# Second attention of a fused two-layer block: the order of energies, masks, sums and joins

### Which function is being tuned?

```python
xn = _layernorm(x)
q = elu(heads(xn @ Wq.T + bq)); k = elu(heads(xn @ Wk.T + bk))       # 8 heads of 16
u = silu(xn @ Wu.T + bu);       v = heads(silu(xn @ Wv.T + bv))
energy = einsum('bhnd,bhmd->bhnm', q, k) * tril(ones(n, n))
out = einsum('bhnm,bhmd->bhnd', energy, v)                            # no softmax
out = u * rms_norm(out, scale)
out = out @ Wo.T + bo
...
x = x + _L1_attn_ref(xn, ...) + _L1_ffn_ref(xn, ...)
```

### Which lines change?

On TensorE the second half of the energies (with the ranks and the table of tiles) goes from behind the column sums to ahead of them, and u's product goes ahead of the transposes of the sums. On VectorE the mask of the first half goes ahead of the addition of the attention's result; in the steps that join expert rows, the join's first half goes ahead of u's last operation, and the state's mask directly behind that. On ScalarE the copy of the sums goes behind the queries' copy and the second energies' copy. On GpSimd the seventh transfer of a step goes behind the powers (roots and inverse deviations). No instruction is added or removed.

```diff
--- before.py
+++ after.py
@@ -1155,6 +1155,16 @@
                     energies(e, 0)
                 if new:
                     v_of(g)
+                if step in RANKS[1] or step == TABLE[1]:
+
+                    pe.wait_ge(sq_ready, y + 1)
+                    pe.wait_ge(uo_ready, y + 1)
+                if step in RANKS[1]:
+                    ranks(1, RANKS[1][step], ranks_bank(1, step))
+                if step == TABLE[1]:
+                    tile_table(1, 3)
+                if old:
+                    energies(e, 1)
                 if has_sums(1, step):
 
                     pe.wait_ge(kv1_ready, min(g, NG))
@@ -1166,16 +1176,8 @@
                         pe.wait_ge(sq_ready, y + 1)
                         m = by_columns(2, 0, ones[:, 0:NARROW], sq1[:])
                     m.then_inc(sums_done, 1)
-                if step in RANKS[1] or step == TABLE[1]:
-
-                    pe.wait_ge(sq_ready, y + 1)
-                    pe.wait_ge(uo_ready, y + 1)
-                if step in RANKS[1]:
-                    ranks(1, RANKS[1][step], ranks_bank(1, step))
-                if step == TABLE[1]:
-                    tile_table(1, 3)
-                if old:
-                    energies(e, 1)
+                if new:
+                    u_of(g)
                 if has_sums(1, step):
                     pe.wait_ge(sums_here, sums_upto(1, step))
                     if last:
@@ -1183,8 +1185,6 @@
                     if step in LOGITS[1]:
                         sums_to_rows(2, P, len(LOGITS[1][step])).then_inc(logits_done, len(LOGITS[1][step]))
                 if new:
-                    u_of(g)
-
                     if last:
                         pe.wait_ge(tot_here, y + 1)
                     elif g >= 1:
@@ -1762,15 +1762,15 @@
                 new, old, last = 0 <= g < NG, 0 <= e < NG, 0 <= y < NG
                 if new:
                     elu_plus_one(q1_exp, g, 0, e1[0], q1[g % 2], q1_max)
+                if old:
+                    mask_energies(e, 0)
                 if 0 <= x < NG:
                     if with_root(x) is not None:
                         inverse_rms(x)
                     add_attention1(x)
                 route(1, step, 3)
-                if old:
-                    mask_energies(e, 0)
-                    if masked_by_dve(e):
-                        mask_copied(e, 0)
+                if old and masked_by_dve(e):
+                    mask_copied(e, 0)
                 if new:
                     elu_plus_one(k1_exp, g, 1, e1[1], k1, k1_max)
                 route(1, step, 0)
@@ -1782,15 +1782,12 @@
                     mask_energies(e, 1)
                     if masked_by_dve(e):
                         mask_copied(e, 1)
+                for n in STATS[1].get(step, ()):
+                    collect0(n, 0)
                 if new:
                     units1(g)
-                if new and step not in STATS[1]:
                     state1(g)
                 route(1, step, 1)
-                for n in STATS[1].get(step, ()):
-                    collect0(n, 0)
-                if new and step in STATS[1]:
-                    state1(g)
                 for n in STATS[1].get(step, ()):
                     collect0(n, 1)
                     statistics(1, n)
@@ -2131,12 +2128,12 @@
                     copy_energies(e, 0)
                 if new:
                     tanh1(v1_done, g, 0, th1[0], v1_ready, v1_tanh)
-                if has_sums(1, step):
-                    keep_sums(1, step, 0 if last else P, P * (1 + len(LOGITS[1].get(step, ()))))
                 if new:
                     queries1(g)
                 if old:
                     copy_energies(e, 1)
+                if has_sums(1, step):
+                    keep_sums(1, step, 0 if last else P, P * (1 + len(LOGITS[1].get(step, ()))))
                 if last:
                     totals(y)
                 if step in LOGITS[1]:
@@ -2372,7 +2369,6 @@
                     roots(y)
                 transfer(4)
                 transfer(5)
-                transfer(6)
                 if step == NG + LEAD:
                     roots(NG - 1)
                 for n in STATS[1].get(step, ()):
@@ -2380,6 +2376,7 @@
                         inverse_deviation(1, n)
                     else:
                         roots_and_deviation(y, n)
+                transfer(6)
                 for i in range(7, len(gathers) + len(sends)):
                     transfer(i)
```

### Where does the old version spend its time?

The page is one execution under the profiler, slowest core; times in us unless marked ns, Lnnn a source line. Parts: engine busy times, 40 slices in busy tenths (PEclk is TensorE's granted clock), DMA queues, the critical chain, the costliest instruction groups (busy, mean ns, idle before and its releaser), DMA issues.

```text
span 886.5 us, 22647 instructions
## 1 busy us (share of the span) xinstructions
PE 824.3 (93%) x7937; PEld 735.8 (83%) x7937; DVE 687.8 (78%) x1812; ACT 580.5 (65%) x1191; POOL 620.8 (70%) x599
## 2 busy tenths in 40 slices
PE   5789989999999999998998999888899999999996
PEld 3678878989999999995666666666899999999995
DVE  6787878987666999988788988899556665567776
ACT  5766474445566678668787787665666666666650
POOL 4157777777105777776888888888877777777662
PEclk9999999999999999999999999999999999999999
DMA  9799999115779999961111111116656555578986
GB/s 262 231 371 359 354 356 327 56 52 145 223 223 293 314 316 281 297 184 56 42 44 37 41 42 42 44 43 217 229 188 187 176 190 189 187 244 267 283 250 209
DMA packets 130995, 173.98 MB, mean 196 GB/s; under 512 B 15810, under 2 KB 85954, under 8 KB 130628
## 3 DMA queue, kind: packets, MB, share of 16 engines
q1 hardware_dynamic: 96864, 124.43, 43.9%
q0 software_dynamic: 16640, 34.37, 12.1%
q10 hardware_dynamic: 17380, 13.73, 5.1%
HBM read 93.64 MB, written 80.97 MB: 197 GB/s over the span
## 4 chain that ended last, share of the span: by engine, by line
PE 54%; DVE 16%; POOL 14%; issue 6%; ACT 5%; DMA 2%; SPq 2%; DVEq 0%; POOLq 0%; ACTq 0%
PE pair L988 14%; POOL sent L2219 8%; PE pair L923 5%; PE pair L925 5%; PE pair L924 5%; PE pair L954 4%; PE pair L832 3%; PE pair L742 3%; ACT a_rows L1858 2%; POOL a_en L2336 2%; DVE X L1668 2%; DVE stats_t L1279 2%; POOL ex_joined L2230 2%; PE pair L749 2%; PE pair L751 1%
## 5 line engine op out<-in xcount | busy, mean ns | idle before, releaser
L2219 POOL DMA_INDIRECT sent<-a_rows,slot x224 | 224.8, 1003 | 67.4 <-issue 64.1
L2230 POOL DMA_INDIRECT ex_joined<-outs,slot x128 | 131.7, 1029 | 81.7 <-DMA outs<-ex_tile_out 46.2
L923 PE MATMUL pair<-ex_x_hi,ex_w_hi 128*128 128x256 f32 x497 | 147.0, 296 | 2.1 <-DVE X L1756 2.1
L925 PE MATMUL pair<-ex_x_hi,ex_w_lo 128*128 128x256 f32 x497 | 140.8, 283 | 0.0
L924 PE MATMUL pair<-ex_x_lo,ex_w_hi 128*128 128x256 f32 x497 | 140.7, 283 | 0.0
L2321 POOL DMA_INDIRECT back<-ex_tile_out,slot x104 | 114.2, 1098 | 37.8 <-issue 27.1
L988 PE MATMUL pair<-ex_down_all,ex_hid 128*128 x1136 | 133.5, 276 | 0.2
L988 PEld LDWEIGHTS pair<-ex_down_all,ex_hid 128*128 128x128 f32 x1136 | 130.0, 192 | 1.8 <-issue 1.8
L2032 ACT ACTIVATE ex_hid<-pair,ex_stage 128x256 f32<-128x256 f32 x284 | 108.0, 491 | 8.9 <-PE pair L925 5.5
L1894 ACT ACTIVATE ex_w_hi<-ex_stage 128x768 fp32r<-128x768 f32 (+1 forms) x72 | 67.3, 935 | 54.1 <-DMA ex_stage<-in_experts 54.1
L923 PEld LDWEIGHTS pair<-ex_x_hi,ex_w_hi 128*128 128x128 f32 x497 | 95.0, 191 | 2.5 <-DVE X L1756 2.3
(11 more groups left out here) (270 smaller groups left out, 2033.3 us busy)
## 6 DMA issues: line engine op xcount, KB each, us to landing
outs<-v_heads SPq DMA_DIRECT2D x8, 4352.0 KB, 37.6
ex_stage<-in_experts SPq DMA_DIRECT2D x72, 322.0 KB
ex_stage<-in_experts SPq DMA_DIRECT2D x72, 320.0 KB, 4.6
ex_tile_in<-sent SPq DMA_DIRECT2D x72, 128.0 KB
outs<-ex_tile_out SPq DMA_DIRECT2D x71, 128.0 KB
ex_joined<-back ACTq DMA_DIRECT2D x15, 512.0 KB, 5.7
ex_tile_in<-sent SPq DMA_DIRECT2D x54, 132.0 KB
X<-in_x SPq DMA_DIRECT2D x16, 256.0 KB, 5.1
```

The lines of the kernel that those rows point to most:

```text
L923: pe.matmul(o[:, of_half], wh, x_hi[i % 2][:, of_half], start=True, stop=False)
L925: m = pe.matmul(o[:, of_half], wl, x_hi[i % 2][:, of_half], start=False, stop=True)
L2219: pool.indirect_dma_start(out=sent[layer], out_offset=bass.IndirectOffsetOnAxis(ap=slot_i[layer][k][:, s, j:j + 1], axis=0), in_=rows[laye ...
L2230: pool.indirect_dma_start(out=joined[g % NJOIN][:, j, k, :], out_offset=None, in_=outs, in_offset=bass.IndirectOffsetOnAxis(ap=slot_i[0][k ...
```

### How fast was the old version?

| what | value |
|---|---|
| time, median of 3 runs | 887.9 us (886.52 to 889.73) |
| the profiled execution: its time, its span | 888.01 us, 886.5 us |
| busy over the span: TensorE, VectorE, ScalarE, GpSimd | 93%, 78%, 65%, 70% |
| 450 to 500 us: TensorE, VectorE, ScalarE, GpSimd busy | 45.55, 44.72, 38.65, 42.02 us of 50 |
| 500 to 550 us: TensorE, VectorE, ScalarE, GpSimd busy | 46.86, 43.36, 39.32, 42.29 us of 50 |
| 550 to 600 us: TensorE, VectorE, ScalarE, GpSimd busy | 44.92, 46.23, 31.98, 42.07 us of 50 |
| granted TensorE clock, 450 to 600 us | 1.00 |
| second energies of a group begin, two steps in a row | 498.05, 511.58 us |

### What happened to the run time?

The kernel now needs 0.98% more time.

The changed kernel took 897.11 us (median of 10 runs, 895.15 to 898.64) against 887.59 us before (886.16 to 892.16): ratio 1.0098, 95% interval 1.0081 to 1.0115. It is slower by about 9.5 us, in the direction forecast, but over three and a half times as far as the 2.6 us forecast, and above the range.

A forecast was written before the change was run, and what follows sets the result against it. No engine alone sets the step; VectorE and TensorE hand work to each other. Losses of 2.4 and 3.0 us, less up to 3.0 from the powers' waits, were netted as about 2.6 us slower: 890.5 us, range 883.5 to 896.

The forecast's parts named there:

- Direction: Whole kernel: slower by about 2.6 us net; chances 0.40 slower by over 0.3%, 0.32 within 0.3%, 0.28 faster.
- the sums' round trip: Second attention, TensorE and ScalarE: sums' transposes (0.44 us) behind u, then copies of 0.17 and 0.20; keys' transposes 0.3 us later.
- The cost that was named and put at nothing: VectorE, second attention: first mask has no addition ahead of it to cover the wait for first energies; no figure given.
- The keys' maximum does not move.: VectorE, second attention: it still ends at 498.65, as mask and addition only change places; u's product ends near 499.9, not 500.7.
- The join fills the wait for tanh.: VectorE, second attention: the join's first half fills the wait for u's tanh, 5.5 us in 8 waits.
- The powers' 3.0 us: VectorE, second attention: 3.0 us in 3 waits should go, as powers precede a transfer of about 1 us; up to 3.0 back.
- The range: Whole kernel's time: 883.5 to 896 us around the predicted 890.5.

### Why was the prediction right in direction and wrong in size?

The main cause of the 9.5 us is that the sums of squares, and behind them the keys' transposes, come late. Two orders do it: on VectorE the first mask goes ahead of the addition into X, and on TensorE the second energies (with the ranks) go ahead of the column sums. The sums wait for the addition, ScalarE copies them out only behind the second energies' copy, and the keys' transposes may not overwrite the PSUM bank until then. Two kernels that ran side by side show what this group of moves is worth. With the mask, the energies, the sums and u in their old order and only the join and the powers changed, the kernel took 893.02 us (kernel before: 891.74, ratio 1.0014); with the group kept, and only the sums' transposes put back ahead of u, 901.79 us (1.0115). At a like granted clock the group is worth some 6 us of these 8.8. Which of its moves weighs most was not separated; of the 9.4 us that the steps of these two kernels differ by in their traces, 3.5 lie in the one step with the last ranks. The second cause is the join ahead of u's last operation, where it collides with GpSimd's mask: 2 to 3.5 us.

- **Direction.** The prediction said that the keys' transposes would begin later and take the work behind them on TensorE along. That came true: with GpSimd's mask cut to an eighth in both kernels, in 12 of 14 steps clearly. Its reason did not. It blamed the sums' transposes standing behind u, and putting just these back gained nothing (1.0115 against 1.0098). So the direction was in part luck.
- **The term that was mis-sized: the sums' round trip.** The prediction had 0.3 us in each of eight steps with a join and 0.5 us in six others, 5.4 us in all, with up to 3.0 us given back. (That leaves 2.4; it said 2.6.) With GpSimd's mask cut in both kernels, so that the collision is nearly out of it, the transposes begin later by 0.01 to 1.56 us a step, 8.6 us in sum, and the two kernels stand 7.25 us apart. The delay starts two links earlier than the prediction looked: in the step that it read, the sums begin 3.97 us behind the maximum with which VectorE makes the queries, instead of 2.5 us. The timeline before showed that they began at 496.97 to 497.18, right behind the addition into X, which ended at 496.87; the prediction moved that addition behind a mask of 1.21 us on VectorE and forgot who waited for it.
- **The cost that was named and put at nothing.** The prediction said that the first mask would have no addition ahead of it to cover the wait for the first energies, and gave this no figure in its sum. Between 430 and 600 us the mask waited so in six steps, 0.54 to 0.81 us each (in none before), and the addition and the sums moved back with it. With GpSimd's mask cut, the seven steps in which only the changed kernel waited so hold 4.8 of the 8.6 us by which the transposes came later. This is a reading of the traces; no run puts the mask back alone.
- **The ranks ahead of the second energies.** The prediction did not price them. In the step of the last ranks TensorE waited 3.9 us for VectorE's choice instead of 0.9, and the step took 17.98 us instead of 12.94: half of what the steps lost in the traces, some of it because TensorE's granted clock was at half there. With this step alone in its old order on three engines it took 15.80 us, and the kernel 896.28 us (1.0100), no clear gain.
- **"The keys' maximum does not move."** It moved by 0.33 us: it began 3.57 us behind the queries' maximum instead of 3.24. Between mask and addition now stand the small operations on the roots, 0.27 and 0.18 us with a gap of 0.26 us behind them, which before cost 0.33 us in all. So u's product ended 0.3 us sooner, counted from the queries' maximum (5.72 us instead of 6.01), not 0.8 us as forecast.
- **The join fills the wait for tanh.** The waits did go (5.5 to 3.9 us, of which one of 2.6 us lies in the step of the last ranks), but the join now falls on GpSimd's second mask, and its operations average 500 ns instead of 386: 7.3 us more busy time of VectorE. This was missed altogether. TensorE waits for u's last operation behind it, 4.8 us in 5 waits that the list before does not have. With the join alone put back the kernel took 894.10 us (1.0071) and that wait was 0.2 us. And VectorE waits for the state's product, 6.1 us instead of 3.6.
- **The powers' 3.0 us.** The wait is gone from the trace, but no experiment isolates what that gave; the mask ahead of it already moved its reader by 1.21 us. With the mask in its old place and the powers still moved, 1.1 us of the wait was left. What the prediction took off for it, up to 3.0 us, was thus not borne out by any run.
- **The range** ended at 896 us. It left no room for a second mechanism.

### What carries over to other kernels?

Before moving an operation behind another, list who waits for it on every engine. Here an addition moved by 1.2 us made a product, a copy, a transpose and a second copy late, and only the end of that row was in view. A wait that vanishes is no gain if the work put in its place shares something with what another engine does at that moment: look at the busy time of groups whose code did not change. A cost that a forecast names needs a figure, if only a bound. And a control is worth its run: shortening GpSimd's mask gained 4.7 us in the kernel before too, so only the remaining 2 to 3 of the 7 us in the changed kernel can be laid to the new order.

### What did the hardware show that was not expected?

- **VectorE waited for GpSimd's mask.** An operation of VectorE with two SBUF tensors as inputs (the join, 0.35 us; a routing operation, 0.29 us) took 1.88 and 1.84 us when GpSimd's mask of 128x1024 in SBUF (1.10 us) fell on it; each ended 0.15 us behind the mask's end in the timeline (504.51 for 504.36, 570.73 for 570.58). In the changed kernel's second attention ten operations, seven of the join and three of the routing, were stretched so, and all ten ended 0.15 us behind the end of a mask. The mask itself took 1.09 to 1.12 us throughout. Operations that read PSUM, as the masks of VectorE, and GpSimd's indirect DMAs beside the join show no such stretch. The Trainium skill, page "SBUF — State Buffer", section "Who interferes with whom", states that a VectorE instruction with two SBUF inputs contends with a GpSimd instruction that reads SBUF. By that rule, the traces agree: with the mask cut to 0.31 us the join's operations averaged 353 ns. The Trainium skill states on the same page, section "Summary: rules for kernel authors", that of such a pair the second one to issue fully blocks until the first finishes. By that rule the timeline seems to differ: the stretched operation starts 0.6 us before the mask (502.63 and 503.26). GpSimd's spans are rough in this profile, so that does not decide it.
- **TensorE's clock fell to half in the step of the last ranks, with a long wait and without.** The changed kernel's table of stretches in that step (busy us of TensorE, weight loads, VectorE, ScalarE, GpSimd; then granted clock, DMA share and rate):

```profile
568.00:570.00 2.00, 0.25 (x3) 0.06 (x1) 2.00 (x5) 1.67 (x3) 1.68 (x3) 1.00 0.10 34
570.00:572.00 2.00, 0.00 (x0) 0.00 (x0) 1.86 (x6) 0.00 (x0) 1.56 (x2) 0.68 0.10 34
572.00:574.00 2.00, 1.81 (x30) 1.65 (x34) 1.85 (x6) 0.00 (x0) 0.97 (x1) 0.50 0.20 68
574.00:576.00 2.00, 2.00 (x22) 1.30 (x19) 1.22 (x1) 1.19 (x2) 0.25 (x1) 0.50 0.00 0
576.00:578.00 2.00, 1.74 (x3) 0.26 (x2) 0.00 (x0) 0.22 (x2) 1.81 (x2) 0.62 0.00 0
578.00:580.00 2.00, 2.00 (x39) 1.68 (x40) 0.69 (x1) 1.96 (x4) 1.03 (x1) 1.00 0.13 42
```

  TensorE had waited 3.9 us for one routing operation. Its clock then fell to 0.50 (1.2 GHz), the second energies took 2.09 us for 1.17 and u 1.91 us for 1.02. But the wait is not shown to be the cause. In the kernel before the clock stayed at 1.00 here. With GpSimd's mask cut in the kernel before, TensorE waited only 0.9 us for the same operation, and its clock still fell to 0.54 between 564 and 566 us; with only the join and the powers changed it fell to 0.50 between 572 and 574 us, again behind a wait of 0.9 us. In the 4 us ahead TensorE had been busy 0.9 to 1.4 us of each 2 us in both, and much the same, 0.9 to 1.5 us, in the kernel before, whose clock did not fall. The fall lasted longer in the changed kernel, from 570 to 578 us against some 4 us. And the run with this step in its old order was not measurably faster; the collision came back there in another operation.
